# A causal diagonal cleared by GpSimd on a copy, or by a mask that TensorE adds in PSUM

**Profile.** How to read it: one execution, slowest core, us unless ns; L and a number is a source line. 1 busy time by engine, 2 the same in 40 slices (tenths; PEclk the granted TensorE clock), 3 DMA queues, 4 the chain that set the end, 5 groups by cost and what they waited for, 6 DMA issues and landing times.

```text
span 1358.4 us, 22060 instructions
## 1 busy us (share of the span) xinstructions
PE 1318.3 (97%) x7336; PEld 651.1 (48%) x7337; DVE 870.6 (64%) x1749; ACT 731.4 (54%) x1101; POOL 374.2 (28%) x609
## 2 busy tenths in 40 slices
PE   7989999999999999999999999899999999999996
PEld 4645333333333333333333333355556777777775
DVE  6778888888888889888888888446321222222221
ACT  4644777777777777777777777531111222222221
POOL 5555211231232232312322223110001333333331
PEclk9999899999999999999999999999998999999998
DMA  7764222322322323323223224156031221111121
GB/s 238 227 205 163 83 77 77 107 97 72 124 86 88 115 78 97 108 71 112 90 88 116 78 95 153 59 215 261 1 104 40 34 35 31 31 31 31 31 32 22
DMA packets 80265, 129.10 MB, mean 95 GB/s; under 512 B 15728, under 2 KB 50288, under 8 KB 79152
## 3 DMA queue, kind: packets, MB, share of 16 engines
q1 hardware_dynamic: 71600, 117.72, 25.9%
q0 software_dynamic: 7296, 9.97, 4.5%
q10 hardware_dynamic: 1280, 0.27, 0.1%
HBM read 82.17 MB, written 45.36 MB: 94 GB/s over the span
## 4 chain that ended last, share of the span: by engine, by line
PE 88%; DMA 2%; DVE 1%; ACT 1%; SPq 1%; issue 1%; POOL 0%; POOLq 0%; ACTq 0%; DVEq 0%
PE ps L746 20%; PE ps L629 14%; PE ps L896 13%; PE ps L728 13%; PE ps L909 7%; PE ps L848 6%; PE ps L859 4%; PE ps L731 3%; PE ps L920 2%; PE ps L641 2%; DMA k_parts<-work 1%; PE ps L637 1%; PE ps L702 1%; PE ps L824 1%; PE ps L886 1%; DMA arena<-rowst 1%
## 5 line engine op out<-in xcount | busy, mean ns | idle before, releaser
L1358 DVE TENSOR_REDUCE mx<-ps 128x1 f32<-128x512 f32 (+3 forms) x960 | 576.6, 648 | 79.3 <-PE ps L629 79.3
L1065 ACT ACTIVATE arena<-ps 128x1024 f32<-128x1024 f32 (+1 forms) x512 | 485.8, 989 | 124.0 <-PE ps L728 116.2
L746 PE MATMUL ps<-arena 128*32 128x512 f32 (+5 forms) x2432 | 291.0, 525 | 0.6 <-ACT arena L1065 0.6
L1255 POOL TENSOR_SCALAR_AFFINE_SELECT arena<-arena 128x128 f32<-128x128 f32 x256 | 74.8, 292 | 510.8 <-ACT arena L1065 501.8
L629 PE MATMUL ps<-arena 96*128 96x512 bf16 x576 | 203.9, 384 | 5.3 <-DMA arena<-k_parts 2.9
L728 PE MATMUL ps<-arena 98*128 98x512 bf16 x624 | 198.5, 381 | 1.4 <-ACT arena L1065 1.0
L896 PE MATMUL ps<-arena,work 128*128 x608 | 186.4, 460 | 0.5 <-issue 0.5
L1665 DVE TENSOR_TENSOR work<-work,ps 128x352 f32<-128x352 f32 x76 | 39.6, 521 | 179.1 <-ACT work L1142 179.1
L896 PEld LDWEIGHTS ps<-arena,work 128*128 128x128 f32 x608 | 112.5, 190 | 57.4 <-issue 1.1
L629 PEld LDWEIGHTS ps<-arena 96*128 96x128 bf16 x576 | 55.5, 96 | 171.8 <-DVE mx L1358 115.0
L1142 ACT ACTIVATE work<-ps 128x352 f32<-128x352 f32 x76 | 35.2, 463 | 167.8 <-PE ps L896 167.8
(11 more groups left out here) (172 smaller groups left out, 1428.7 us busy)
## 6 DMA issues: line engine op xcount, KB each, us to landing
arena<-in_experts SPq DMA_DIRECT2D x8, 2176.0 KB, 16.8
o_parts<-work SPq DMA_DIRECT2D x63, 256.0 KB, 7.7
arena<-k_parts SPq DMA_DIRECT2D x48, 198.1 KB
arena<-k_parts SPq DMA_DIRECT2D x48, 132.1 KB
k_parts<-work SPq DMA_DIRECT2D x16, 300.0 KB, 4.4
q_parts<-work SPq DMA_DIRECT2D x12, 384.0 KB, 4.4
arena<-q_parts SPq DMA_DIRECT2D x48, 96.0 KB
work<-recip_rows SPq DMA_DIRECT2D x16, 256.0 KB
```

Source lines behind the costliest of these rows:

```text
L746: mm = pe.matmul(ps[32 * q:32 * q + VW, 6, b0:b1], vst[0:kn, r % VR, TT + kt if cross else kt, :], pr[0:kn, c0:c0 + b1 - b0], start=(phase ...
L1065: act.activation(pr[:, c0:c0 + n], ps[:, 2 * (g % 2):2 * (g % 2) + 2, :].rearrange("p b n -> p (b n)")[:, 0:n], ACT.Exp, scale=SCALE).then ...
L1255: pool.affine_select(out=exps, in_=exps, pattern=[[1, P]], compare_op=ALU.is_ge, fill=0.0, base=0, channel_multiplier=-1).then_inc(S["mask ...
L1358: return dve.tensor_reduce(m, out, AX_X, ALU.max)
```

**Old kernel.**

- median of 3 runs: 1357.88 us (1356.91 to 1360.2)
- the profiled execution's own time: 1360.2 us
- its span in the trace: 1358.4 us
- busy share of the span: PE, DVE, ACT, POOL: 97%, 64%, 54%, 28%
- mean granted TensorE clock: 0.987 of full speed

**Reference program.**

```python
x = x + tanh(g_xattn[0]) * xattn(layernorm(x), ctx, ...)
# in xattn, for each of 4*16 = 64 (sequence, head) pairs:
att = einsum('bhqd,bhkd->bhqk', q, k) * scale          # 512 x 512
att = where(causal, att, -inf)
y = softmax(att) @ v
attc = einsum('bhqd,bhkd->bhqk', qc, kc) * scale       # 512 x 1601
y = y + softmax(attc) @ vc
# then y @ Wp + bp, and
x = x + tanh(g_ffn[0]) * ffn(layernorm(x), ...)        # shared expert + top 2 of 7
```

**Modification.** The piece "diag" and the two pieces "left" are replaced by three others that cover the causal blocks: "pair" (query tiles 0 and 1), "self 2" and "self 3" (one query tile each, all its keys up to and including the diagonal block). The mask is now added by TensorE: into each diagonal block it accumulates a product of a bf16 identity with a bf16 copy of the mask (0 for allowed keys, -1e30 for future ones). "pair" holds two query tiles of 256 columns, the unused block of tile 0 filled by the same mask product. VectorE reduces the three banks from PSUM straight into `mneg[:, 0, :]`; the copy by ScalarE, the select by GpSimd, the reduction of the copy, and their semaphores go. There are 16 pieces before and after; their order changes, so that the first 12 are the cross pieces. One 128x256 copy of the mask to bf16 is made in the setup.

```diff
-CROSS_PIECES = [("cross", qt, j) for qt in range(TT) for j in range(NCH)]
-MAX_PIECES = CROSS_PIECES[0:3] + [("diag",)] + CROSS_PIECES[3:] + [("tail",), ("left", 1), ("left", 3)]
+MAX_PIECES = [("cross", qt, j) for qt in range(TT) for j in range(NCH)] + [("tail",), ("pair",), ("self", 2), ("self", 3)]
 NMAX = len(MAX_PIECES)
-NDVE = NMAX - 1
-DIAG = 3
-LEFT = {1: [(1, 0), (2, P)], 3: [(3, 0)]}
...
+        maskq = sb("maskq", [P, 2 * P], BF16)
...
-        mx = sb("mx", [P, 2, TT, NCH + 1])
+        mx = sb("mx", [P, TT, NCH + 1])
...
-                elif kind == "diag":
-                    for qt in range(TT):
-                        mm = pe.matmul(out[:, qt * P:(qt + 1) * P], qs[:, qt * P:(qt + 1) * P],
-                                       ks[0:KROWS, qt * P:(qt + 1) * P], start=True, stop=True)
+                elif kind == "pair":
+                    pe.matmul(out[:, 0:2 * P], identb[:, :], maskq[:, :], start=True, stop=False)
+                    pe.matmul(out[:, 0:P], qs[:, 0:P], ks[0:KROWS, 0:P], start=False, stop=True)
+                    pe.matmul(out[:, 2 * P:4 * P], qs[:, P:2 * P], ks[0:KROWS, 0:2 * P], start=True, stop=False)
+                    mm = pe.matmul(out[:, 3 * P:4 * P], identb[:, :], maskq[:, 0:P], start=False, stop=True)
                 else:
-                    for qt, c0 in LEFT[MAX_PIECES[c][1]]:
-                        mm = pe.matmul(out[:, c0:c0 + qt * P], qs[:, qt * P:(qt + 1) * P], ks[0:KROWS, 0:qt * P],
-                                       start=True, stop=True)
+                    qt = MAX_PIECES[c][1]
+                    n = (qt + 1) * P
+                    pe.matmul(out[:, 0:n], qs[:, qt * P:(qt + 1) * P], ks[0:KROWS, 0:n], start=True, stop=False)
+                    mm = pe.matmul(out[:, n - P:n], identb[:, :], maskq[:, 0:P], start=False, stop=True)
                 return mm
...
                 if before[0] == "max":
-                    if before[1] == BACK + DIAG:
-                        if 0 <= step < NU - 2:
-                            pe.wait_ge(S["diag_in"], step + 3)
-                    else:
-                        n = step * NDVE + (before[1] + 1) - (before[1] > BACK + DIAG)
-                        if n > 0:
-                            pe.wait_ge(S["max_red"], min(n, NREDUCED))
+                    n = step * NMAX + (before[1] + 1)
+                    if n > 0:
+                        pe.wait_ge(S["max_red"], min(n, NU * NMAX - MAXED))
...
-            def diag_out(u):
-
-                act.wait_ge(S["max_mm"], u * NMAX + (BACK + DIAG + 1))
-                act.wait_ge(S["diag_max"], u + 2)
-                act.activation(router[:, 0:T], bank_of("max", BACK + DIAG), ACT.Copy).then_inc(S["diag_in"], 1)
...
-            def diag_mask(v):
-
-                pool.wait_ge(S["diag_in"], v + 1)
-                pool.affine_select(out=diag, in_=diag, pattern=[[0, TT], [-1, P]], compare_op=ALU.is_ge, fill=LOW, base=0,
-                                   channel_multiplier=1).then_inc(S["diag_masked"], 1)
...
+                elif piece[0] == "pair":
+                    m, out = mneg[:, 0, 0:2], out.rearrange("p (q k) -> p q k", q=2)
                 else:
-                    n = 3 if piece[1] == 1 else 1
-                    m, out = left_mx[piece[1]], out[:, 0:3 * P].rearrange("p (n k) -> p n k", n=n)
+                    m, out = mneg[:, 0, piece[1]:piece[1] + 1], out[:, 0:(piece[1] + 1) * P]
                 return dve.tensor_reduce(m, out, AX_X, ALU.max)
...
-            def diag_reduce(v):
-
-                dve.wait_ge(S["diag_masked"], v + 1)
-                if v:
-                    dve.wait_ge(S["m_all"], v)
-                dve.tensor_reduce(mx[:, 0, :, 2], diag, AX_X, ALU.max).then_inc(S["diag_max"], 1)
...
-                    dve.tensor_reduce(mneg[:, :, :], mx[:, :, :, :], AX_X, ALU.max).then_inc(S["m_all"], 1)
+                    dve.tensor_reduce(mneg[:, 1, :], mx[:, :, :], AX_X, ALU.max).then_inc(S["m_all"], 1)
...
+                    dve.tensor_copy(maskq[:, :], masks[:, 0:2 * P])
                     dve.tensor_copy(identb[:, :], ident[:, :]).then_inc(S["setup_done"], 1)
```

More of the change, by code:

```diff
@@ L99 @@
 MAXED = NMAX + DONE
-NREDUCED = NU * NDVE - (MAXED - 2)
 LN_SUMS_AT, LN_STD_AT, LN_ROWS_AT = [15, 20, 20, 20], [10, 15, 15, 15], [8, 11, 11, 11]
@@ L244, in program @@
         pr = big[:, 0:BUF_END]
-        mx = sb("mx", [P, 2, TT, NCH + 1])
-        self_mx = mx[:, 0, :, :].rearrange("p q s -> p (q s)")
-        left_mx = {1: self_mx[:, 7:10], 3: self_mx[:, 12:13]}
+        mx = sb("mx", [P, TT, NCH + 1])
         mneg = sb("mneg", [P, 2, TT])
@@ L260, in program @@
         router = sb("router", [P, 4 * NT * E8])
-        diag = router[:, 0:T].rearrange("p (q k) -> p q k", q=TT)
         lg, key, s1, s2 = [router[:, NT * E8 * i:NT * E8 * (i + 1)].rearrange("p (t e) -> p t e", t=NT)
@@ L333, in program @@
         names = ("loaded first_load early late masks_load x_first seq1 seq2 seq3 setup_done ln_done std_ready sqrt_done prep_mm prep_freed hi_done mid_done "
-                 "split_done scr0 scr1 scr2 scr3 scr4 scr5 stack0 stack1 stack2 stack3 v_ready qk_done exp_done pv_done max_mm max_red diag_in diag_masked diag_max mx_clear mcols_clear "
+                 "split_done scr0 scr1 scr2 scr3 scr4 scr5 stack0 stack1 stack2 stack3 v_ready qk_done exp_done pv_done max_mm max_red mcols_clear "
                  "m_all m_hi m_split rows_tr rows_evac rows_ready masked o_evac o_written parts_free den_in num_in den_half den_sum num_half num_sum recip_done recip_out recip_in y_cross y_self y_done dve_chain "
@@ L810, in _ @@
             pe.wait_ge(S["late"], LATE)
-            pe.wait_ge(S["max_red"], NREDUCED)
+            pe.wait_ge(S["max_red"], NU * NMAX - MAXED)
             pe.wait_ge(S["rows_evac"], NU)
@@ L1076, in step @@
                         rows_load(u + 1, (r + 1) % NR)
-                    if g == 2 and nxt2:
-                        diag_out(u)
             for k in range(NB, NS):
@@ L1157, in _ @@
             pool.memset(mcols[:, :], 0.0).then_inc(S["mcols_clear"], 1)
-            pool.memset(mx[:, :, :, :], -3e38).then_inc(S["mx_clear"], 1)
-            pool.wait_ge(S["mx_clear"], 1)
             pool.memset(v_all[:, :, VT - 1, :], 0.0).then_inc(S["pool_chain"], 1)
@@ L1178, in _ @@
                 fill_rows(r, 3 + 3 * r)
-            def diag_mask(v):
-                pool.wait_ge(S["diag_in"], v + 1)
-                pool.affine_select(out=diag, in_=diag, pattern=[[0, TT], [-1, P]], compare_op=ALU.is_ge, fill=LOW, base=0,
-                                   channel_multiplier=1).then_inc(S["diag_masked"], 1)
-                pool.wait_ge(S["diag_masked"], v + 1)
-            n_before = 0
             for n, p in enumerate(pieces):
@@ L1195, in _ @@
                     pool.wait_ge(S["split_done"], s)
[L1196 to L1199, removed]
                 pool.wait_ge(S["mid_done"], s + 1)
@@ L1267, in step @@
                 mask(u, 2, TT)
-                if nxt2:
-                    diag_mask(u + 2)
                 if h == DENS_IN:
@@ L1275, in step @@
                     outputs(group)
-            for v in range(2):
-                if n_before < pieces.index(("max", v, DIAG)) + 7:
-                    diag_mask(v)
             pool.wait_ge(S["prep_freed"], len(pieces))
@@ L1350, in reduce_bank @@
                     dve.wait_ge(S["m_all"], v)
+                if piece[0] == "pair" and v:
+                    dve.wait_ge(S["m_split"], v)
                 if piece[0] == "cross":
-                    m = mx[:, 1, piece[1], piece[2]:piece[2] + 1]
+                    m = mx[:, piece[1], piece[2]:piece[2] + 1]
                 elif piece[0] == "tail":
-                    m, out = mx[:, 1, :, NCH], out[:, 0:TT * TAIL].rearrange("p (q k) -> p q k", q=TT)
-                else:
-                    n = 3 if piece[1] == 1 else 1
-                    m, out = left_mx[piece[1]], out[:, 0:3 * P].rearrange("p (n k) -> p n k", n=n)
+                    m, out = mx[:, :, NCH], out[:, 0:TT * TAIL].rearrange("p (q k) -> p q k", q=TT)
+                elif piece[0] == "pair":
+                    m, out = mneg[:, 0, 0:2], out.rearrange("p (q k) -> p q k", q=2)
+                else:
+                    m, out = mneg[:, 0, piece[1]:piece[1] + 1], out[:, 0:(piece[1] + 1) * P]
                 return dve.tensor_reduce(m, out, AX_X, ALU.max)
@@ L1375, in max_parts @@
                     if v:
-                        dve.wait_ge(S["max_red"], (v + 1) * NDVE - (MAXED - 2))
-                        dve.wait_ge(S["m_split"], v)
-                    dve.wait_ge(S["diag_max"], v + 1)
-                    dve.tensor_reduce(mneg[:, :, :], mx[:, :, :, :], AX_X, ALU.max).then_inc(S["m_all"], 1)
+                        dve.wait_ge(S["max_red"], v * NMAX + (NMAX - MAXED))
+                    dve.tensor_reduce(mneg[:, 1, :], mx[:, :, :], AX_X, ALU.max).then_inc(S["m_all"], 1)
                 if i == 1:
@@ L1392, in _ @@
```

(6 more changed lines are left out.)

**Outcome.** Run time went up by 0.9%.

| | median us | lowest to highest | runs |
|---|---|---|---|
| before | 1357.70 | 1356.91 to 1360.20 | 4 |
| after | 1369.99 | 1369.27 to 1372.23 | 4 |

The ratio is 1.009, with a 95% interval of 1.0073 to 1.0107, which is 9.9 to 14.5 us. The forecast was 1374.3 us with a range of 1370.5 to 1378.5: the direction held, the size did not.

The account below looks back on a forecast made before the run. The prediction took TensorE to bound the main loop: 1357.9 us before, plus 16.9 for the added mask columns, less 0.5 ahead of the loop, gave 1374.3 us, between 1370.5 and 1378.5.

Parts of the forecast that it names:

- TensorE bounds the loop: Main loop, 432 to 548 us: TensorE sets the time, busy 116.00 of 116.00 us, and the chain of waits runs through it alone.
- The price of the columns: Causal pieces in the loop: 640 more mask columns a step on TensorE, at 0.43 us for 1024, cost 0.27 us a step.
- Work taken from ScalarE and GpSimd is worth nothing by itself: Main loop: ScalarE's copy, GpSimd's select and one reduction go, none of them on the chain of waits.
- VectorE does not become the limit: Main loop: causal reductions take 0.14 us more a step, in an engine with 13 us idle out of 116.
- the period rises by the full price of the columns: Main loop: 0.27 us more a step, for 63 of the 64 heads, adds 16.9 us.
- The 0.5 us for the head: Ahead of the loop: VectorE's copies of the diagonal bank go, about 1 us may come back; 0.5 us taken off the sum.

**Why the prediction had the sign right and the size wrong.**

**Main cause.** The kernel is slower because TensorE, which has next to no free time in the main loop (58 ns in a step of 11.4 us), got 640 columns of mask products more for each of 64 heads. The kernel before with nothing but these columns added took 1.0099 of its time (1.0079 to 1.0119), as against 1.009 (1.0073 to 1.0107) for the whole change, and its loop has the same period (the median distance from step to step is 11.663 and 11.660 us, before 11.434). With the mask products taken out of the changed kernel (128 columns of a real product put in for one of them), and all else of the change kept, the time was that of before (ratio 0.9997, 0.9987 to 1.0007).

**TensorE bounds the loop: right.** It is busy for 116.00 of 116 us after the change too, and the columns came out in the time, whichever kernel they were added to.

**The price of the columns: right.** The prediction priced 640 columns at 0.27 us, by 0.43 us for 1024. The kernel before lost 0.054 us a step in a wait, the gap that is told below; with that wait alone removed its period was 11.380 us, and against this the columns cost 11.660 - 11.380 = 0.28 us.

**Work taken from ScalarE and GpSimd is worth nothing by itself: right but for the gap below.** The kernel before with the columns added keeps all of that work, the changed kernel has none of it, and the periods are 11.663 and 11.660 us. With ScalarE's copy and GpSimd's select gone and the mask products left out, the period was 11.427 us, as against 11.434 before, with 128 columns more: those are worth 0.05 us, as much as the gap that closed.

**VectorE does not become the limit: right.** It has 103.02 us of work in 116, before 102.86, and with the mask products left out, all its reductions kept, the loop was as fast as before.

**The step that failed: the period rises by the full price of the columns.** The prediction multiplied 0.27 us by 63 and got 16.9 us; the period rose by 0.226 us, which is 14.2 us over 63. It took the chain of waits, all TensorE, and the busy time of 116.00 of 116 us for a proof that TensorE had no idle time to fill. It had 58 ns a step (54 ns of the period). The matmul of 128 columns that turns the maxima into rows (the rows matmul) waited for VectorE's last small operation, and it stood in the chain of the kernel before with 0.10 to 0.12 us, where the other matmuls of 128 columns had 0.06. The ends of matmuls are modelled in this profile and cover such a gap, so the busy time does not show it.

The added columns closed the gap: they lie ahead of the rows matmul in each step, and when TensorE reaches it, VectorE is ready. In the kernel before with the columns alone, all of VectorE's work kept, the 58 ns were gone too. So the term was 0.28 for the columns less 0.054 for the gap: 0.226 us a step. That is 2.7 us of the 4.1 us by which the forecast (16.4 us longer) missed the measured 12.3. The Trainium skill (Perfetto Trace Analysis, section Identifying the Most-Contended Engine) says that the busy share of matmuls is no good measure of how close TensorE is to its roofline, because matmuls are pipelined. This trace agrees: 116.00 of 116 us with 58 ns lost in each step.

**Where the gap came from.** VectorE's last operation before the rows matmul reads two tensors in SBUF, 8 columns each. In 54 of 58 steps of the kernel before it started while GpSimd's copy of the next head's values was running, took 255 to 306 ns, and ended 19 to 23 ns after that copy; in the other 4 it took 166 ns. In those 4 the operation ahead of it was held instead (a tensor_scalar of 8 columns with one SBUF input, 171 to 173 ns in the other steps): three times GpSimd's copy began 7 ns before it, it took 428 ns and ended 26 ns after the copy, and these are the three periods that are 0.15 us longer; once it was GpSimd's select, 9 ns before it, and it took 307 ns. After the change the last operation comes earlier than the copy and takes 166 to 169 ns in all 58. With the copy made to wait for it in the kernel before, the period fell from 11.434 to 11.380 us and the time by 3.4 us (ratio 0.9979, 0.997 to 0.9988); cutting a reduction ahead of it short, so that VectorE is ready 0.5 us earlier, gave the same (ratio 0.9976, 0.9964 to 0.9988). The Trainium skill (SBUF — State Buffer, section Who interferes with whom) says that a VectorE instruction with two SBUF inputs and a GpSimd instruction that reads SBUF share a read interface, and that the shared ports are an exclusive lock. This trace agrees, by the end 19 to 23 ns behind the copy.

**What a closed gap lets through.** With the gap gone and no mask products in the loop, TensorE waited in three to five of 58 steps for ScalarE's copy of the sums, up to 0.5 us each. That took back 1.0 of 3.1 us where the reduction was cut short, and the changed kernel with its mask products has no such step.

**What was left out of the sum.** The 0.5 us for the head was too little, as the next paragraph tells, and at the end of the loop, between the last two rows matmuls, the scores now wait 1.0 us for the DMA that brings the rows, before 0.4 us; this period grew by 0.90 us.

**The head and the part behind the loop.** The profiled execution was 9.7 us longer after the change. The periods make 13.9 us, but the head of the kernel (up to the fourth rows matmul) was 2.1 us and the part behind the loop 2.0 us shorter. The part behind the loop has nothing to do with the change: it took 505.4 to 505.8 us in the traces of all five other kernels of this case, three of them the kernel before with one small edit, and 507.7 us only in the trace of the kernel before, which has 6.8 us more there at the lower of the clock's two levels (1.2 GHz) than each of the others.

In the head the prediction's term was 0.5 us; 2.1 us came, and 1.5 of them lie between the second and the third rows matmul. That distance was 13.2 us before and 12.8 us in each of the two kernels that only remove the gap, and 3.8, 3.0 and 3.0 us of it ran at 1.2 GHz. It was 11.6 to 11.9 us in the changed kernel, in the changed kernel without mask products and in the kernel before with the columns added, where none of it did. The stretches of the kernel before:

```profile
124.00:136.00 12.00, 10.04 (x41) 5.35 (x39) 9.32 (x18) 6.13 (x12) 7.67 (x10) 1.00 0.62 204
136.00:148.00 12.00, 10.58 (x50) 3.48 (x53) 8.04 (x16) 8.62 (x11) 4.04 (x8) 0.72 0.27 86
```

The same two stretches after the change:

```profile
124.00:136.00 12.00, 10.11 (x44) 5.54 (x42) 9.19 (x18) 6.22 (x12) 7.29 (x9) 1.00 0.54 177
136.00:148.00 12.00, 10.63 (x72) 3.82 (x73) 10.55 (x20) 9.59 (x12) 3.29 (x7) 1.00 0.29 88
```

TensorE was about as busy ahead of 136 us in both (10.04 and 10.11 of 12 us), and the granted clock fell to 0.72 in the mean in one and stayed at 1.00 in the other.

**Left open.** The four traces without mask products in the loop have a stretch at 1.2 GHz that begins between 133 and 137 us, the two with them have none there. Whether the added columns keep the clock up in this place isn't shown, with one trace of each kernel; over whole executions the mean granted clock was 0.986 to 0.994 for the kernel before and 0.988 to 0.993 for the two with the columns. The head also varies without the clock: the kernel before with the columns added reached its fourth rows matmul at 159.8 us, the changed one at 161.8 us.

**What to carry to other kernels.**

An engine that is busy for the whole of a stretch in the profile can still lose time once a step: compare each matmul of the chain with others of its size, and look for a weight load that starts only just ahead of its matmul. Work added upstream of such a wait is partly free, so the price of added work is its time less the gap that it fills; and a gap so small can be removed by moving a third engine's instruction by a few hundred nanoseconds. Where a wait is for several engines, take the one whose end stands at a constant distance from the start that it releases, not the one that is named.

**What the runs showed of the hardware that was not expected.**

- A VectorE operation of 8 columns with two SBUF inputs took 166 to 169 ns alone, and up to 427 ns when GpSimd's copy began 5 ns earlier (the kernel before with the added columns); each time it ended some 20 ns behind the GpSimd instruction. When the copy began 16 ns after it (the changed kernel without mask products), it took 168 ns. GpSimd's select on 128 columns did the same as the copy where it was running at the start (208 to 272 ns in the kernel with the short reduction).
- A VectorE operation of 8 columns with one SBUF input (a tensor_scalar from float32 to bf16) was held too: 428 ns in place of 171 to 173 when GpSimd's copy began 7 ns before it.
- When the copy began only 2 to 4 ns earlier (three steps of the kernel before with the added columns), VectorE's operation took 168 ns, and the copy 0.45 us in place of 0.41.
- From the end of VectorE's last operation to the weight load that waited for it, it took 115 to 117 ns.
- A matmul of 128 columns inside a row of others costs 0.06 us of the chain whether it starts a bank or adds to it: a mask product is as dear as a product of real operands.
